# Attention and channel mixing in one kernel: x of two blocks ahead of exp(q)'s transposes, queries on other banks, the first mixing in another order

## What was changed

Five edits. x of block 1 is loaded ahead of the transposes of block 0's exp(q). GpSimd loads wk2 ahead of wr, and wv2 once x of block 1 has landed. The queries of every block but the first use banks 4, 6, 2, 4 instead of 2, 4, 6, 2, and the waits move with them. In the first mixing, ScalarE and VectorE take their work in another order, and the transposes and mixings stand one tile later among the products with m_sb. The adds of bo to x of block 1 are made one step later, and those of the last block between its queries.

```diff
-    def q_pair(t):
-        return [2, 4, 6, 2][t]
+    def q_pair(w, t):
+        return [2, 4, 6, 2][t] if w == 0 else [4, 6, 2, 4][t]
...
         load_x(0)
+        load_x(1)
         transpose_q(0)
-        load_x(1)
         e.wait_ge(gtm, NCH)
         load_x(2)
...
         load_xq(0)
         e.wait_ge(pmm, 16)
+        load_w(wk2, wkT_h, l_wkf)
         load_w(wr, wrT_h, l_wr)
-        load_w(wk2, wkT_h, l_wkf)
+        load_xq(1)
+        e.wait_ge(l_xw[1], 64)
         load_w(wv2, wvT_h, l_wv2)
-        load_xq(1)
...
# q_tile: tile 0 now waits for what tile 1 waited for, 1 for what 2 did, 2 for uev
# u_tile, first two of a block:
-                e.wait_ge(qex, NT * w + 4)
+                e.wait_ge(qex, NT * w + 3)
...
# kf_window, m = 2 and 3:
-                    e.wait_ge(qex, NT * min(w + 1, NW - 1) + 3)
+                    e.wait_ge(qex, NT * min(w + 1, NW - 1) + 2)
...
# TensorE, first mixing
         for j in range(8):
             u_tile(1, j)
-            if j < 5:
-                h_transpose(0, 3 + j)
+            if 1 <= j < 6:
+                h_transpose(0, 2 + j)
...
# ScalarE
-        for t in range(3):
-            q_exp(1, t)
+        q_exp(1, 0)
+        q_exp(1, 1)
         h_evict(0, 0)
+        q_exp(1, 2)
         h_evict(0, 1)
         q_exp(1, 3)
...
# VectorE
-            if c >= 4:
-                add_bo(1, c - 4)
+            if c >= 5:
+                add_bo(1, c - 5)
...
         for j in range(8):
             u_tile(0, j)
+            if j == 1:
+                add_bo(1, 3)
...
         mix(0, 0)
+        q_max(1, 3)
         mix(0, 1)
-        q_max(1, 3)
         q_sums(1)
-        mix(0, 2)
         for j in range(8):
             u_tile(1, j)
-            if j < 5:
-                mix(0, 3 + j)
+            if 1 <= j < 7:
+                mix(0, 1 + j)
         for w in range(NW):
             if w == NW - 2:
-                for t in range(NT):
-                    add_bo(w + 1, t)
...
             for t in range(NT):
                 if w + 2 < NW:
                     q_max(w + 2, t)
                 z_stats(w, t)
+                if w == NW - 3:
+                    add_bo(NW - 1, t)
```

More of the change, by code:

```diff
@@ L489, in q_tile @@
                     e.wait_ge(kex, NS)
[L490 to L494, removed]
                 elif w == 1:
@@ L499, in q_tile @@
                     e.wait_ge(thv, 8 * (w - 1))
-            elif t == 2:
+            elif t == 1:
                 if w == 0:
-                    e.wait_ge(gac, 2 * NS)
+                    e.wait_ge(gac, 2 * NS - 2)
                 elif w == 1:
@@ L506, in q_tile @@
                     e.wait_ge(zt, 8 * (w - 1))
+            elif t == 2:
+                if w == 0:
+                    e.wait_ge(gac, 2 * NS)
+                else:
+                    e.wait_ge(uev, 8 * w)
             else:
@@ L510, in q_tile @@
                 for h in range(2):
-                    m = e.matmul(bank(q_pair(t) + h), xq[:, i * T + 128 * t:i * T + 128 * (t + 1)],
+                    m = e.matmul(bank(q_pair(w, t) + h), xq[:, i * T + 128 * t:i * T + 128 * (t + 1)],
                                  wq[:, i * D + 512 * h:i * D + 512 * (h + 1)],
@@ L697, in q_exp @@
                 e.wait_ge(qtr[t], 16 * w)
-            e.activation(qn[t][:], pair(q_pair(t)), ACT.Exp, bias=nmx[w % 2][:, t:t + 1],
+            e.activation(qn[t][:], pair(q_pair(w, t)), ACT.Exp, bias=nmx[w % 2][:, t:t + 1],
                          scale=1.0, accum_out=qs[w % 2][:, t:t + 1]).then_inc(qex, 1)
@@ L872, in q_max @@
                 e.wait_ge(qex, NT * (w - 1))
-            e.tensor_reduce(nmx[w % 2][:, t:t + 1], pair(q_pair(t)), AX.X, ALU.max,
+            e.tensor_reduce(nmx[w % 2][:, t:t + 1], pair(q_pair(w, t)), AX.X, ALU.max,
                             negate=True).then_inc(qmx, 1)
```

## The program it belongs to

```python
q = softmax(x @ Wq, axis=-1)               # per token
k = softmax(x @ Wk, axis=-2)               # over the tokens
v = x @ Wv
ctx = k.T @ v / sqrt(64)
x = layernorm(x + (q @ ctx / 1024) @ Wo + bo)

xp = x shifted by one token
xr = mu_r * x + (1 - mu_r) * xp
xk = mu_k * x + (1 - mu_k) * xp
out = sigmoid(xr @ W_r.T) * (relu(xk @ W_k.T) ** 2 @ W_v.T)
x = layernorm(x + out)
```

## Where the time went without the edit

| what | value |
|---|---|
| time, median of 3 runs | 927.03 us (926.25 to 927.34) |
| the profiled execution: its time, span of the slowest core | 927.69 us, 926.2 us |
| TensorE busy | 873.6 us (94%) |
| VectorE / ScalarE busy | 613.9 us (66%) / 347.5 us (38%) |
| granted clock, mean of a core | 0.983 to 0.989 |
| granted clock, 300 to 313 us, and 313 to 328 us | 1.00, and 0.67 |
| granted clock, 365 to 375 us | 0.71 |
| four transposes of exp(q), block 0: from issue to landing | 5.8 to 27.0 us |
| DMA, 280 to 320 us | busy tenths 9 nearly throughout, 206 GB/s |

### Profiler output for the unedited kernel

How to read it: one execution, slowest core, us unless ns; L and a number is a source line. 1 busy time by engine, 2 the same in 40 slices (tenths; PEclk the granted TensorE clock), 3 DMA queues, 4 the chain that set the end, 5 groups by cost and what they waited for, 6 DMA issues and landing times.

```text
span 926.2 us, 13183 instructions; the slowest of 8 cores (917.8 to 926.2 us)
## 1 busy us (share of the span) xinstructions
PE 873.6 (94%) x4160; PEld 409.4 (44%) x4160; DVE 613.9 (66%) x1032; ACT 347.5 (38%) x772; POOL 57.5 (6%) x85
## 2 busy tenths in 40 slices
PE   5889999999999577999999999999999999989996
PEld 2334444444445233445445445445444444434442
DVE  1256676676783265677777767777777777776755
ACT  2533222222224103445516426335435444416442
POOL 0021110100200000000100100100000000010000
PEclk9999999999999889899999999999999999999999
DMA  9999999896799913200730540470280190012022
GB/s 268 321 173 153 185 158 132 117 128 86 97 174 209 224 60 58 35 1 1 158 115 1 88 185 1 66 207 1 43 232 1 24 222 29 12 35 91 1 92 91
DMA packets 117235, 98.91 MB, mean 107 GB/s; under 512 B 72880, under 2 KB 100528, under 8 KB 117168
## 3 DMA queue, kind: packets, MB, share of 16 engines
q1 hardware_dynamic: 85888, 65.56, 28.9%
q0 software_dynamic: 31280, 32.51, 25.3%
HBM read 97.00 MB, written 16.78 MB: 123 GB/s over the span
## 4 chain that ended last, share of the span: by engine, by line
PE 80%; SPq 7%; DMA 4%; DVE 4%; issue 2%; ACT 1%; POOL 1%; DVEq 0%; POOLq 0%; ACTq 0%
PE pd L566 12%; PE pd L423 12%; PE pd L532 12%; PE pd L511 10%; PE pd L407 10%; PE pd L596 10%; PE pd L585 10%; SPq L264 3%; PE pd L548 3%; DMA xt<-xT 2%; DMA wk_f<-wk 2%; SPq L228 1%; DVE xw L922 1%; DMA xw<-x 1%; SPq L235 1%
## 5 line engine op out<-in xcount | busy, mean ns | idle before, releaser
L532 PE MATMUL pd<-m_sb,qT 128*128 128x512 bf16 x512 | 117.0, 388 | 7.6 <-ACT qn L698 3.7
L407 PE MATMUL pd<-xt,wk_sb 128*128 128x512 bf16 x512 | 119.4, 379 | 3.4 <-DMA xt<-xT 3.0
L596 PE MATMUL pd<-wv_sb,ka 128*128 128x512 bf16 x512 | 121.0, 379 | 0.0
L585 PE MATMUL pd<-wr_sb,xr 128*128 128x512 bf16 x512 | 120.9, 379 | 0.0
L423 PE MATMUL pd<-xn,kn 128*128 128x512 bf16 x512 | 119.0, 379 | 0.2 <-DVE g_acc L838 0.2
L511 PE MATMUL pd<-wq_sb,xq 128*128 128x512 bf16 x512 | 112.3, 379 | 1.0 <-DVE xw L893 1.0
L566 PE MATMUL pd<-xk,wk_sb 128*128 128x512 bf16 x512 | 112.0, 379 | 0.0
L651 ACT ACTIVATE kx<-pd,nm 128x512 bf16<-128x512 f32 x64 | 44.0, 687 | 142.2 <-DVE nm L824 118.8
L747 ACT ACTIVATE th<-pd 128x512 f32<-128x512 f32 x64 | 38.4, 600 | 131.6 <-PE pd L585 131.6
L838 DVE SCALAR_TENSOR_TENSOR g_acc<-g_acc,al,pd 128x512 f32<-128x512 f32 x112 | 82.4, 747 | 4.0 <-issue 0.8
L532 PEld LDWEIGHTS pd<-m_sb,qT 128*128 128x128 bf16 x512 | 50.7, 100 | 70.4 <-issue 14.8
(11 more groups left out here) (78 smaller groups left out, 880.9 us busy)
## 6 DMA issues: line engine op xcount, KB each, us to landing
xw<-x SPq DMA_DIRECT2D x32, 512.0 KB, 6.6
out<-xw SPq DMA_DIRECT2D x31, 512.0 KB, 3.6
xn<-x POOLq DMA_DIRECT2D x16, 512.0 KB, 11.8
xq<-xT POOLq DMA_DIRECT2D x8, 1024.0 KB, 10.2
xt<-xT POOLq DMA_DIRECT2D x7, 1024.0 KB, 14.8
wa_f<-wavT SPq DMA_DIRECT2D x16, 256.0 KB, 14.4
wo_f<-wo SPq DMA_DIRECT2D x8, 512.0 KB, 10.9
wk_f<-wk SPq DMA_DIRECT2D x8, 512.0 KB, 15.0
```

What stands on the lines that cost most here:

```text
L407: m = e.matmul(bank(s % 4), wk[:, c * D + 128 * i:c * D + 128 * (i + 1)], xt[w % 2][:, i * T:(i + 1) * T], start=(i == 0), stop=(i == 7))
L532: m = e.matmul(bank(2 + h), qT[:, d * T + 128 * t:d * T + 128 * (t + 1)], m_sb[:, d * D + 512 * h:d * D + 512 * (h + 1)], start=(d == 0), ...
L585: m = e.matmul(bank(4 + j % 2), xr[w % 2][:, k * T + 128 * t:k * T + 128 * (t + 1)], wr[:, k * D + 512 * h:k * D + 512 * (h + 1)], start=( ...
L596: m = e.matmul(bank(6 + j % 2), ka[:, k * T + 128 * t:k * T + 128 * (t + 1)], wv2[:, k * D + 512 * h:k * D + 512 * (h + 1)], start=(k == 0 ...
```

## Expected

TensorE was taken to bound the kernel, busy 873.6 of 926.2 us. The terms 16.8 - 5 + 7 + 2 gave 20.8 us less, so 927.0 becomes 906.2 us, range 899 to 917.

## Measured

Change in run time: -2.7%.

The changed kernel takes 902.11 us (median of 4 runs, 899.83 to 902.96), and the kernel before 927.18 us beside it. That is the median of four executions, one of which (1028.37 us) was in a slower state in which the chip runs now and then; the other three have a median of 927.03 us, and the ratios here are of such undisturbed executions alone. The ratio is 0.9729, with a 95% interval from 0.9705 to 0.9753: 25.1 us less. The executions that were profiled took 927.69 and 899.83 us, 27.9 us apart; the second is the shortest of the changed kernel's four.

What follows compares the result with a forecast made beforehand.

Steps and rivals of the forecast that it cites:

- The main cause: Products that build m_sb: with x of block 1 asked for some 31 us earlier and one add fewer, the hole goes, about 16.8 us.
- The transposes: First product with exp(q), block 0: transposes behind another 2 MB make TensorE wait about 5 us, estimated between 0 and 15.
- this yielding: Loads beside block 0's transposes: the last weights yield only until x of block 1 has landed; no separate size given.
- The last block: Last block's queries: the adds fill VectorE's gaps, so most of the 2.70 us wait goes, 2 us.
- The first mixing: First mixing: waits of 1.01, 1.60 and most of 3.71 us and the slow clock go, less a new wait; 7 us.
- The small new wait for the last mixed tile: First mixing: a small new wait for the last mixed tile, about 1 us, already counted within the 7 us.
- Other banks in the other blocks: Other blocks: TensorE hardly waits there, so other banks change nothing.

## Looking back

### Why the forecast held in direction and size, and where its steps missed

The forecast was 906.2 us, and the kernel takes 902.1. The main cause was seen rightly; two terms were mis-sized, and a third came out right by errors that cancel.

**The main cause.** The change gains its time mainly by closing one hole, in the products that build m_sb. VectorE works through a fixed program. Ahead of its copy of the last chunk of transposed g (gt), and of two evictions of m_sb, stood an add of bo to x of block 1, and this x was loaded only after the DMA transposes of exp(q). TensorE's last product reads that chunk, and so TensorE stood still 15.2 us on the slowest core (8.8 to 16.9 us on the eight). The product behind the hole took 5.29 instead of 3.62 us, because the granted clock had fallen to 0.50 in the stretch from 320 to 330 us, the 1.2 GHz level. The forecast counted 16.8 us for this, and the trace gives 16.81. The hole takes both, an add in the way and an x that comes late. Moving the four adds alone, with x as late as ever, closed it on all cores, and the ratio to the kernel before was 0.984; so the late x and the full queues did not stop TensorE there by themselves. Asking for x earlier, alone, gave 0.985.

**The transposes, forecast to cost 5 us: the step that failed.** The forecast said that the transposes of exp(q), now behind another 2 MB in the same queue, would make TensorE wait some 5 us for the first tile. TensorE waited for them 0 us on the slowest core and 1.7 us on one of the other seven. The transposes did stay in the queue longer (36.1 for 31.4 us), but wv2, the last of the weights, had been held back until x of block 1 had landed, and with it away the first tile landed at 305.7 us, 12 us before it was read (302.5 to 306.1 us on the eight cores). The forecast named this yielding and gave it no worth. With the weights alone put back in their old order, all at once, the first tile landed at 323.6 us on the slowest core, 0.8 us ahead of its reader, and six cores waited 1.2 to 3.3 us. So even there 5 us would have been too much, and the time was the same within its interval (ratio 0.9722). The forecast also looked at the wrong tile. In the changed kernel wv2 runs beside the later transposes, and the third tile is the close one: it landed at 323.5 us, 2.1 us ahead of its reader, and it is the tile that one core waited 1.7 us for. With x of block 1 put back behind the transposes, and wv2 held back as in the changed kernel, the transposes left the queue in 24.6 us, and that kernel still ran at 0.976 of the kernel before.

**The last block, forecast at 2 us.** It gained 3.66 us. The wait shrank as forecast, from 2.70 to 0.63 us; the forecast left out that the 48 matmuls behind the wait had run partly at the lower clock, 12.12 instead of 10.52 us. This 1.6 us is the error. It was the same effect that had been counted at the two other waits, and its row was in sight. With the last block's adds alone put back, waits of 2.70 us came back on all eight cores and 12.17 us of work on the slowest, while the time (ratio 0.9743, against 0.9729) is too coarse to show it.

**The first mixing, forecast at 7 us.** The two stretches around it gained 0.48 and 6.97 us, and the sum is right partly by luck. It was made of three waits that go (1.01, 1.60 and 3.71 us) and 1.7 us of slow clock behind the last, less a new wait. Counted too low was the slow clock: behind the eight matmuls that lost these 1.7 us, twelve more instructions lost another 1.2 us (1.06 and 2.67 us, instead of 0.60 and 1.89). Not counted were about 1 us of small waits between the products in the new order, as an estimate from the starts of TensorE's rows, and a wait of 0.53 us in block 0's products, behind an add that was moved there. The small new wait for the last mixed tile, forecast at about 1 us, measured 0.77 us. The new banks and the new order of the first mixing alone, on the kernel before, gave 6.5 us (ratio 0.9930, interval 0.9913 to 0.9946). The banks take the wait of 1.01 us ahead of block 1's queries, which lies ahead of everything that was reordered; how the rest divides between banks and order stays open.

**Other banks in the other blocks, forecast at nothing.** From block 1's first matmul of L566 to the same place in block 6 TensorE needed 424.03 us before and 424.03 after.

**What the sum hides.** The forecast's terms came to 20.8 us, those of the trace come to 27.9, and the medians to 25.1. Of the 7.1 us between the first two, 5 are the wait for the transposes and 1.7 the last block. The changed kernel's profiled execution is the fastest of its four. A late transpose may make the difference: with the same loads, in the kernel with the last block's adds put back, one core waited 3.5 us for the third tile and then lost 1.7 us to the clock. That is shown for that execution only; for the unprofiled ones it is a guess.

On the clock, the Trainium skill states in "TensorE: Matmul & The Clock Gate", section "What's actually happening", that the gate knows two states, and an idle TensorE falls to the lower. The traces agree: granted 0.50 from 320 to 330 us, in and behind the hole, and 1.00 in the same stretch with the hole gone.

On the queues, the Trainium skill states in "DMA: Bandwidth & Descriptors", section "Issuing engines are not separate DMA queues", that transfers of all issuing engines run on the same 16 DMA engines and interleave. The runs agree: holding back a load of GpSimd's queue (with the first two weights swapped) took the transposes of SyncE's queue from 31.4 to 24.6 us on the slowest cores, and from 27.3 to 31.5 down to 14.1 to 24.9 over all eight.

### What to carry to other kernels

When TensorE waits for a fast engine that has nothing to do, look at what that engine itself stands at: an operation with late data blocks everything behind it in its program, and moving this operation can be worth as much as moving the load (0.984 and 0.985 here). Where loads of several queues are under way at once, holding back the one that is needed last lets the ones ahead of it land earlier; but look at what runs beside it once it starts, as here the third transpose. And price a wait with the work behind it: here the wait of 2.7 us was followed by a loss of 1.6 us in slow matmuls, and the one of 3.7 us by 2.9.

### What the runs showed of the hardware

- A DMA transpose of one 128 x 1024 bf16 tile held SyncE's queue for 1.2 to 22.7 us and took 3.1 to 37.4 us to land, in block 0 and over all cores and kernels. The four of block 0 together held it, over the 8 cores, for 27.3 to 31.5 us in the kernel before (2 MB of x ahead, wv2 beside them), and for 14.1 to 24.9 us with wv2 held back until they were through. With 4 MB of x ahead it was 34.3 to 38.4 us with wv2 beside the first of them, and 34.1 to 38.8 us with wv2 held back until x had landed (32.5 to 40.9 in another kernel with the same loads). So there the holding back did not shorten the queue. In the kernel that differs from the changed one in the weights alone, the first tile landed at 318.0 to 323.6 us instead of 302.5 to 306.1, and the third at 319.8 to 325.2, about as late as in the changed kernel (319.1 to 324.8).
- The load of wv2 took 62.0 us to land when it was issued at 243.1 us beside other weights, and 22.0 us when it was issued at 301.2.
- The same program on 8 cores with their own data gives holes of 8.8 to 16.9 us in one execution, and waits of 0 to 4.3 us that go back to x or a transpose in the kernels with the loads moved. With several near waits at once, the slowest core picks the worst of them, and a cure that works on five cores (x behind the transposes, weights held back) shows only in part in the time.
- Ahead of the last product for m_sb, waits of 1.75, 2.59 and 2.75 us were followed by matmuls at full speed (3.61 us for 16), and waits of 1.99 and 2.24 us by matmuls that took 5.30 us. The cost of a short wait is not settled by its length alone.
